# Two AdaLN transformer layers on one core: identity turns, earlier weight turns and a reordered first expert run

### Which function is being tuned?

```
mod = silu(c) @ wmod                      # shift, scale and gate of both halves of a layer
h = layernorm(x) * (1 + ca) + sa
x = x + ga * attention0(h)                # 16 query heads, 8 key heads of 64, tanh clamp, causal
h = layernorm(x) * (1 + cb) + sb
x = x + gb * experts(h)                   # per expert e: acc + cw[:, e] * (relu2(h @ up[e].T) @ down[e].T), plus a shared one
h = layernorm(x) * (1 + ca) + sa
x = x + ga * attention1(h)                # low-rank attention with rope, 16 heads
h = layernorm(x) * (1 + cb) + sb
h = silu(lin1(h)) * lin2(h)               # the gated network
x = x + gb * lin(gelu(lin(gelu(lin(h)))))
```

### What does the change do?

Identity turns whose result nothing reads are put into PE's order of work at several places of the setup, of `attention0` and of `moe` (148 in all). In the last iteration of `attention0` the turns of the experts' weights stand further ahead, on PE and on ACT. In run 0 of `moe` the up matmuls 6 to 9 and the x and router of run 2 stand ahead of down matmul 2. The loads for `mlp` are sent after the routing weights of run 2 rather than at the start of `moe`, and their conversion to float16 begins two runs later. In `mlp` the first output matmul goes ahead of a matmul of the first layer.

```diff
+def keep_busy(pe, c, bank, turns):
+    for _ in range(turns):
+        pe.transpose(bank[:, 0:P], c.id32[:, :], c.id32[:, :])
 # setup, tensor
             pe.wait_ge(s_id, 4)
+            keep_busy(pe, c, psw, 22)
             pe.wait_ge(s_silu, 2)
...
             last.then_inc(s_mod, 1)
+            keep_busy(pe, c, psw, 10)
 # attention0, tensor
                 if 0 <= n - 1 < B:
+                    if n == B:
+                        for m in range(3):
+                            pe_turn_following(pe, m)
                     pe_weighted_values(pe, n - 1, 6)
-                if n == B:
-                    for m in range(3):
-                        pe_turn_following(pe, m)
...
                 if 0 <= n - 1 < B:
+                    if n == B:
+                        for m in range(3, 6):
+                            pe_turn_following(pe, m)
                     pe_heads_back(pe, n - 1, 0)
...
+                if n == -1:
+                    keep_busy(pe, c, pS, 14)
                 if 0 <= n + 1 < B:
                     pe_turn_k(pe, n + 1, 0)
+                if n == -1:
+                    keep_busy(pe, c, pS, 10)
                 if 0 <= n - 1 < B:
+                    if n == B:
+                        pe_turn_following(pe, 6)
+                        keep_busy(pe, c, pO[0], 6)
                     pe_out_project(pe, n - 1)
-                if n == B:
-                    for m in range(3, 6):
-                        pe_turn_following(pe, m)
...
+                if n == -1:
+                    keep_busy(pe, c, pS, 8)
                 if 0 <= n + 1 < B:
                     pe_turn_q(pe, n + 1, 0)
+                if n == -1:
+                    keep_busy(pe, c, pS, 8)
+                if 0 <= n + 1 < B:
                     pe_turn_q(pe, n + 1, 1)
...
-                if n == B:
-                    pe_turn_following(pe, 6)
...
+                if n < -1:
+                    keep_busy(pe, c, pS, (8, 18)[n + 3])
                 if 0 <= n + 3 < B:
                     pe_transpose_x(pe, n + 3)
+                if n < -1:
+                    keep_busy(pe, c, pS, 10)
 # attention0, scalar: taking turns 3 to 5 goes ahead of act_take_heads(n - 1, 0), turn 6 stays
 # moe, sync
-            ahead(sp)
...
+                if n == 2:
+                    ahead(sp)
 # moe, tensor
-                if 0 <= n + 2 < RUNS:
+                if n == -2:
+                    keep_busy(pe, c, pU[0], 8)
+                if n != 0 and n + 2 < RUNS:
                     pe_front(pe, n + 2)
+                if n < 0:
+                    keep_busy(pe, c, pU[0], 8)
...
                 if 0 <= n < RUNS:
+                    if n == 0:
+                        for u in range(6, IT):
+                            pe_up(pe, n, u)
+                        pe_front(pe, n + 2)
+                        pe_route(pe, n + 2)
                     pe_down(pe, n, 2)
                     for u in range(6, IT):
-                        pe_up(pe, n, u)
+                        if n:
+                            pe_up(pe, n, u)
                         pe_down(pe, n, u - 3)
 # moe, scalar: in run 0 relu 6 to 9, then modulate and exp of run 2, go ahead of square 6
             act.wait_ge(s_up, IT * n + u + 1)
+            if n == 0 and u >= 6:
+                act.wait_ge(s_sq, u - 3)
...
-                if 3 <= n < 3 + MLP_HALVES:
-                    halve(act, n - 3)
+                if 5 <= n < 5 + MLP_HALVES:
+                    halve(act, n - 5)
 # mlp, tensor
+                if 0 <= n < RUNS:
+                    pe_out(pe, n, 0)
                 if 0 <= n + 1 < RUNS:
                     pe_first(pe, n + 1, 3, 0)
-                if 0 <= n < RUNS:
-                    pe_out(pe, n, 0)
                 if 0 <= n + 1 < RUNS:
                     pe_first(pe, n + 1, 3, 1)
```

More of the change, by code:

```diff
@@ L158, in setup @@
         psm = ctx.enter_context(nc.psum_tensor("psm", [D, 2, BANK], F32))
+        psw = ctx.enter_context(nc.psum_tensor("psw", [P, BANK], F32))
         s_c = [sem(f"c{l}") for l in range(2)]
@@ L868, in _ @@
                     act_take_values(act, n + 1, 1)
+                if n == B:
+                    for m in range(3, 6):
+                        act_take_following(act, m)
                 if 0 <= n - 1 < B:
@@ L889, in _ @@
                 if n == B:
-                    for m in range(3, MOE_TURNS):
-                        act_take_following(act, m)
+                    act_take_following(act, 6)
                 if 0 <= n < B:
@@ L1369, in _ @@
                     act_relu(act, n, 5)
-                if 0 <= n + 2 < RUNS:
+                if n != 0 and n + 2 < RUNS:
                     act_exp(act, n + 2)
-                if 3 <= n < 3 + MLP_HALVES:
-                    halve(act, n - 3)
+                if 5 <= n < 5 + MLP_HALVES:
+                    halve(act, n - 5)
                 if 0 <= n < RUNS:
                     act_square(act, n, 5)
+                    if n == 0:
+                        for u in range(6, IT):
+                            act_relu(act, n, u)
+                        act_modulate(act, n + 2)
+                        act_exp(act, n + 2)
                     for u in range(6, IT):
-                        act_relu(act, n, u)
+                        if n:
+                            act_relu(act, n, u)
                         act_square(act, n, u)
```

### What does the profiler show before the change?

The page is one execution under the profiler, slowest core; times in us unless marked ns, Lnnn a source line. Parts: engine busy times, 40 slices in busy tenths (PEclk is TensorE's granted clock), DMA queues, the critical chain, the costliest instruction groups (busy, mean ns, idle before and its releaser), DMA issues. The chain is left out here.

```text
span 2051.4 us, 39649 instructions
## 1 busy us (share of the span) xinstructions
PE 1975.4 (96%) x14373; PEld 1309.4 (64%) x14373; DVE 1644.2 (80%) x3891; ACT 1471.6 (72%) x1986; POOL 633.9 (31%) x866
## 2 busy tenths in 40 slices
PE   5999999999999999999799999899999997999998
PEld 3677777777777777778344444577777773444443
DVE  5988889888988888875577776588888886888886
ACT  3877887788778887786477777567777764666665
POOL 2444554455445544454000000144444440000000
PEclk8999999999999999999899999999999997999999
DMA  2400000000000000000555555000000000000000
GB/s 88 107 22 22 22 15 18 22 22 22 12 22 22 22 12 22 22 22 12 140 125 117 107 112 125 1 2 2 2 2 2 2 2 1 11 16 13 14 17 16
DMA packets 52288, 69.34 MB, mean 34 GB/s; under 512 B 8912, under 2 KB 29568, under 8 KB 52096
## 3 DMA queue, kind: packets, MB, share of 16 engines
q1 hardware_dynamic: 52096, 66.82, 14.0%
HBM read 45.30 MB, written 4.72 MB: 24 GB/s over the span
## 5 line engine op out<-in xcount | busy, mean ns | idle before, releaser
L904 POOL TENSOR_SCALAR_AFFINE_SELECT pr<-pr 128x512 f32<-128x512 f32 x256 | 201.5, 811 | 374.1 <-ACT pr L827 374.1
L450 PE MATMUL a_pO<-va,pr 128*128 128x66 f32 x2048 | 303.3, 271 | 1.9 <-POOL pr L904 1.5
L450 PEld LDWEIGHTS a_pO<-va,pr 128*128 128x128 f32 x2048 | 272.4, 192 | 18.9 <-issue 15.4
L1745 ACT ACTIVATE c_pr<-c_pS 128x1536 f32<-128x1536 f32 x128 | 185.9, 1452 | 93.8 <-PE c_pS L1552 93.8
L1792 POOL TENSOR_SCALAR_AFFINE_SELECT c_pr<-c_pr 128x512 f32<-128x512 f32 x256 | 176.3, 718 | 212.7 <-DVE c_pr L1644 212.7
L793 ACT ACTIVATE sq<-a_pW 128x512 f32<-128x512 f32 x192 | 114.4, 597 | 151.0 <-PE a_pW L391 148.4
L821 ACT ACTIVATE th<-a_pS 128x1536 f32<-128x1536 f32 x128 | 186.0, 1453 | 30.1 <-PE a_pS L435 29.6
L451 PE MATMUL a_pO<-va,pr 128*128 128x66 f32 x1024 | 198.2, 275 | 0.0
L827 ACT ACTIVATE pr<-th 128x1536 f32<-128x1536 f32 x128 | 190.5, 1489 | 3.1
L435 PE MATMUL a_pS<-qs,k 128*128 128x512 f16 (+1 forms) x1024 | 187.3, 326 | 1.0 <-issue 1.0
L1106 PE MATMUL b_pD<-b_a,b_dn 128*128 128x512 f32 x320 | 165.1, 599 | 5.9 <-DVE b_a L1246 5.4
(11 more groups left out here) (246 smaller groups left out, 4350.4 us busy)
## 6 DMA issues: line engine op xcount, KB each, us to landing
b_cwB<-b_by_expert SPq DMA_DIRECT2D x64, 512.0 KB, 8.0
k<-k SPq DMA_DIRECT2D x64, 256.0 KB, 3.5
x<-in_L_attn_tokens_dram SPq DMA_DIRECT2D x8, 512.0 KB, 7.3
out_dram<-x SPq DMA_DIRECT2D x16, 256.0 KB, 2.3
d_h<-in_L_ffn_h_w_dram SPq DMA_DIRECT2D x2, 1024.0 KB, 7.1
b_by_expert<-b_cwT SPq DMA_DIRECT2D x64, 8.0 KB, 1.5
wmod<-in_L_wmod_dram SPq DMA_DIRECT2D x2, 384.0 KB, 4.0
d_w<-in_L_ffn_w_w_dram SPq DMA_DIRECT2D x3, 256.0 KB, 3.2
```

What stands on the lines that cost most here:

```text
L450: pe.matmul(out, w[:, hh * N + t * P:hh * N + (t + 1) * P], v[:, 0, p, :], start=True, stop=t == 0)
L904: last = gp.affine_select(out=part, in_=part, compare_op=ALU.is_ge, fill=0.0, base=0, pattern=[[0, HPG], [1, P]], channel_multiplier=-1)
L1745: act.activation(pr[g][:, :, :], pS[:, :, 0:N + P], ACT.Exp, scale=float(1.0 / np.sqrt(np.float32(DQ)))).then_inc(s_ex, 1)
```

### What were the times without the change?

| what | value |
|---|---|
| median time | 2048.47 us |
| profiled execution, its own time / its span | 2053.15 us / 2051.4 us |
| PE (matmul) busy | 1975.4 us, 96% |
| PEld (weight load) busy | 1309.4 us, 64% |
| DVE (VectorE) busy | 1644.2 us, 80% |
| ACT (ScalarE) busy | 1471.6 us, 72% |
| POOL (GpSimd) busy | 633.9 us, 31% |
| mean granted clock of PE | 0.982 |
| granted clock at 30 to 35 and 35 to 40 us | 0.82, 0.50 |
| DVE busy at 30 to 45 us | 4.82 + 4.70 + 4.82 us of 15 |
| granted clock at 965 to 970, 970 to 975, 975 to 980 us | 0.84, 0.82, 0.66 |
| granted clock at 985 to 990, 990 to 995, 1005 to 1010 us | 0.55, 0.50, 0.60 |
| routing weights `cwB`, 512 KB each, issue to landing | 8.0 us (median) |

### Faster or slower?

Change in run time: -0.47%.

The changed kernel takes 2037.34 us (median of five runs, 2034.72 to 2039.72) against 2048.47 us for the kernel before (median of five, 2046.51 to 2050.95). The ratio is 0.9953 with a 95% interval of 0.9934 to 0.9972: faster, by 9.6 us (5.7 to 13.5). The profiled execution took 2038.42 us, its span is 2036.4 us.

The account below looks back on a forecast made before the run. The prediction took the matrix engine (96% busy) to bound every stage, so only its waits and slow stretches could be won. Terms 4.0 + 4.4 + 4.6 = 13.0 us gave 2035.5 us, between 2029.5 and 2041.5.

Parts of the forecast that it names:

- Before the first scores: First samples of attention: identity turns keep the clock up, winning 2.6, 0.7 and 1.3 us, less 0.6 us delay; together 4.0 us.
- The end of attention: Experts' weights turned inside the mask wait win 2.1 us; a faster output projection and smaller pieces bring it to 4.4 us.
- The first run of moe: Start of the experts: four up matmuls and the third run's x fill the 5.41 us routing-weight wait; 4.6 us won.
- Late loads: Start of the experts: sending weight loads late wins nothing, since the routing weights were already sent after them.
- The output matmul of the gated network: Gated network: sent ahead it fills the 0.35 us gf wait, but the uf wait remains; 0 to 0.1 us a run, counted 0.
- The way to slower: Stage ends: clock stays low, a third of 148 turns (10 us) on the path; about 2056 us, slower given 0.02.

Follow-up runs that it names:

- run 0: Not a follow-up kernel: the first pass of the experts' stage (moe) inside every kernel; reordered alone against the kernel before, ratio 0.9998 (0.9986 to 1.0010).
- run 2: Not a follow-up kernel: the third pass of the experts' stage (moe) inside every kernel, whose x and router the change moves ahead; no time of its own.
- run 1: Not a follow-up kernel: the second pass of the experts' stage (moe) inside every kernel, whose gate ends a measured stretch, 35.59 us before, 32.14 us changed.

### Why was the prediction right in sum and one term too high?

The kernel went from 2048.47 to 2037.34 us. The prediction was 2035.5 us, within 2029.5 to 2041.5, from three terms: 4.0 us before the first scores, 4.4 us at the end of attention, 4.6 us in the first run of moe, and nothing from the rest. The main cause of the outcome is work that now lies inside waits at the stage ends, above all the experts' weights turned at the end of attention (4.8 us), then the faster matrix engine before the first scores (4.1 us) and the first run of moe (2.5 us, less 0.7 us lost ahead of the routing weights' arrival).

- **Before the first scores, predicted 4.0 us, measured 4.1 us.** It was said that identity turns hold the clock up and win 1.3 us before 27 us, 0.7 us from 30 to 45 us, where VectorE limits, and 2.6 us in the three projections ahead of the first scores, less 0.6 us of delay. Between the two main profiles the four matmul halves that had started at 26.87 us came 1.4 us sooner, the stretch from there to the last projections shrank by 0.9 us and the projections by 2.3 us (5.29 to 2.99 us): 4.6 us in this pair, 4.1 us in the means. With the changed kernel the first four halves of these projections took 2.07 us instead of 3.73, the granted clock at 35 to 40 us was 1.00 instead of 0.50, and VectorE was busy 5.00 of those 5 us. Four profiles with the turns reached the first scores at 48.7 to 49.8 us, four without at 52.9 to 54.0 us. The Trainium skill says of this clock, in "TensorE: Matmul & The Clock Gate", Part 1, that "the default state is throttled, and activity releases the throttle"; the trace agrees: in the changed kernel the granted clock stood at 0.50 from 15 to 20 us, where the engine had idled 2.98 us ahead of the turns at 17.95 us, and at 1.00 from 35 to 40 us, where turns filled the pauses.
- **The end of attention, predicted 4.4 us, measured 4.8 us.** The prediction had 2.1 us for ten turns taken off the path, 1.5 us for the output projection at full speed and 0.8 us for small pieces. From the weighted values behind the mask to the start of the projection it took 8.75 us before and 6.06 us now (2.7 us), from the projection to the gate 3.48 and 2.03 us (1.45 us), and behind the gate 0.3 us; the projection alone took 3.44 us and now 1.99, where about 1.9 had been predicted. The slow clock of the projection goes away with the weight turns moved into the pauses ahead of it: it took 1.99 to 2.00 us in all four profiles with them moved, and with all 148 identity turns taken out it still took 2.00 us, and the gates of samples 30 and 31 stood 13.69 us apart, against 13.71 with them. With the identity turns alone that distance was 17.87 us, against 17.85 and 19.23 us in two profiles of the kernel before. So the six identity turns there win nothing once the weight turns are moved; in the old order they win between nothing and 1.4 us. From the gate of sample 30 to the first x of the experts' stage it is 19.33 us in that kernel without turns and 24.16 us in the mean of four profiles with the old order (23.79, 23.81, 23.85 and 25.17), and nothing else of the change stands in this stretch. Against the first three the gain is 4.5 us, so the predicted 4.4 us may be nearer than the means say.
- **The first run of moe, predicted 4.6 us, measured 1.8 us: the step that failed.** It was counted that four up matmuls (3.4 us) and an x leave the stretch behind the wait for the routing weights, and that the slow clock behind it shrinks. From the first multiplication with these weights to the gate of run 1 it took 35.59 us in the profile that the prediction read, and 34.16 to 34.28 us in three others with the old order: the slow stretch read there was longer than usual. With the new order it took 32.1 us in all four. So the order of run 0 wins 2.5 us in the mean, and 2.1 us where the old order meets a short slow stretch. The 4.3 us of matrix work moved ahead (3.4 us of up matmuls, the rest x and router) were not all won, for two limits stand behind the wait. With run 0 reordered alone the matrix engine waited 1.17 us for the fifth product with the routing weights, and VectorE had itself idled 1.08 us until the second half of these weights landed, 4.87 us behind the first product; in the old order the fifth product came 5.6 to 5.9 us behind the first in the two profiles of the kernel before, and no transfer held it. Then the engine waited 1.08 us for the next x, which VectorE makes behind the routing of run 2. In the changed kernel the second half of the weights held VectorE for 1.05 us and the x for 1.07 us. The prediction had named VectorE as the next limit and not priced it; it had not named the second half of the weights. Against the 2.5 us stand 0.7 us in front of the weights' arrival, which the turns ahead of the router may cost: in the changed kernel eight of them took 1.91 us at the lower clock, and the router started 2.75 us behind the first x, where it had been 1.91 us. That the turns cause the 0.7 us is not shown: with all turns taken out and the rest of the change kept the router started at 2.23 us and the first product still came 20.93 us behind the first x, 20.99 in the changed kernel.
- **Late loads, predicted 0, no gain shown.** With loads and output matmul both put back the kernel stood at 0.9962 of the kernel before (0.9948 to 0.9976), the whole change at 0.9953 (0.9934 to 0.9972). From the first x of moe to the first product with routing weights the two profiles with turns and early loads took 21.57 and 21.63 us, the two with turns and late loads 20.89 and 20.99 us; but without turns three with early loads took 20.04 to 20.85 us and the one with late loads 20.93 us. So a gain of half a microsecond is neither shown nor excluded.
- **The output matmul of the gated network, predicted 0, measured 0.** The wait for gf shrank from 0.35 to 0.18 us and the one for uf grew from 0.24 to 0.53 us; 15 runs took 300.56 us in the mean of five profiles with the old order and 300.56 us in the mean of three with the new one.
- **The way to slower** needed turns that run slowly and stand on the path. At most 0.7 us of that was seen, in the first run of moe, and not 10 us.

What stays open: with run 0 reordered alone the kernel was timed at 0.9998 of the kernel before (0.9986 to 1.0010), so the 2.5 us rest on the timelines and lie inside that interval only near its end. The stretch behind it, from the last run of moe to the first gate of attention1, took 41.5 to 42.1 us in three of the four profiles with run 0 reordered and 39.4 us in the fourth, in the old order 41.3 and 41.6 us in two and 39.3 and 39.4 us in two; whether the new order makes the long case more frequent, and so gives part of its gain back, is not known. The weights turned in the waits were not tried as the only part of the change.

### What carries over to other kernels?

Fill a wait at a stage end with work that has to be done anyway before filling it with dummy work. At the end of attention here it left the path and held the clock as well, and dummy matmuls then added nothing. The dummy matmuls of this kernel paid where the pipeline fills and nothing real was at hand; ahead of a needed matmul they can stand in its way, as eight of them took 1.91 us at the lower clock. When work is moved ahead of a late arrival, price the engine that feeds the work left behind it, and ask whether the arrival comes in parts. Take the length of a slow-clock stretch from more than one profile.

### What did the runs show of the hardware that was not expected?

Two executions of the same code differ by several microseconds in stretches that nothing changed. The passage from the gate of the experts' last run to the first gate of attention1 took 39.26 to 39.40 us in three of eight profiles and 41.25 to 42.13 us in five. The granted clock tells the two apart: in the three it stood at 0.50 once behind the experts (in the second profile of the kernel before from 1305 to 1309 us), in the five twice (in its first profile from 1306 to 1310 and from 1320 to 1323 us). The start of the gated network, first x to first gate, took 35.63 to 37.35 us. In the first run of the experts, too, the second matmul behind the wait for the routing weights took 1.91 and 1.68 us in the two profiles of the kernel before, and the third 1.92 and 1.02 us. The Trainium skill states in "TensorE: Matmul & The Clock Gate", Part 1, that the window in which activity is watched runs freely and does not start with the kernel; that fits these rows. The stretch from the first scores to the gate of sample 30 is another matter: 905.11 to 908.85 us in the eight profiles, at a granted clock of 1.00 from 100 to 940 us in both profiles of the kernel before; gates of neighbouring samples stand 28.9 or 29.25 us apart, and not for the same samples each time. No run here tells what causes it.

The granted clock has to be held against durations: in the first profile of the kernel before it was given as 1.00 from 20 to 25 us, while four matmul halves of 128 x 512 took 3.76 us there and 1.98 us from 26.87 us on.
